# Token stages moved into the tower's block, four streams in two laps, and a first convolution over 128 rows

**Profiler page.** One profiled execution on the slowest core, in us unless ns is written; L12 is line 12 of the kernel. 1 busy time (PEld: TensorE's weight loads), 2 busy tenths in 40 slices (PEclk: granted clock), 3 DMA queues, 4 the chain that ended last, 5 costly groups with the idle time before them and its releaser, 6 DMA issues. The chain is left out here.

```text
span 3246.4 us, 69653 instructions
## 1 busy us (share of the span) xinstructions
PE 2750.5 (85%) x26194; PEld 1773.9 (55%) x26194; DVE 1466.3 (45%) x2754; ACT 1098.6 (34%) x1772; POOL 516.7 (16%) x855
## 2 busy tenths in 40 slices
PE   6989899889898998999898989998989476666667
PEld 4647465556465655555565556565645244444444
DVE  3435353234354432344444324444543256565656
ACT  1324243523242344233333433333335322222222
POOL 1121221111221221121222111122121100000000
PEclk8989899969899989898999887999999788888888
DMA  6444443443445333435353245353532100000000
GB/s 157 94 118 108 130 103 101 82 113 88 129 103 137 95 96 74 129 88 139 93 143 105 72 81 129 81 149 104 134 118 48 53 4 4 3 4 3 4 0 3
DMA packets 177077, 277.51 MB, mean 85 GB/s; under 512 B 84497, under 2 KB 106529, under 8 KB 167025
## 3 DMA queue, kind: packets, MB, share of 16 engines
q1 hardware_dynamic: 89328, 197.16, 23.8%
q0 software_dynamic: 87424, 75.99, 9.7%
HBM read 113.23 MB, written 85.98 MB: 61 GB/s over the span
## 5 line engine op out<-in xcount | busy, mean ns | idle before, releaser
L401 PEld LDWEIGHTS z_bank<-pix_t,UT 80*128 80x128 f32 x4096 | 573.6, 207 | 154.6 <-issue 120.8
L401 PE MATMUL z_bank<-pix_t,UT 80*128 80x128 f32 x4096 | 605.1, 295 | 60.3 <-DMA UT<-VS 60.3
L450 ACT ACTIVATE X<-z_bank,conv_b 128x512 f32<-128x512 f32 x512 | 351.9, 687 | 820.8 <-PE z_bank L401 820.8
L513 DVE COPY XT<-p_bank 128x512 f32<-128x512 f32 x384 | 264.5, 691 | 623.9 <-PE p_bank L408 623.9
L286 POOL DMA_DIRECT2D T<-U x384 | 246.9, 643 | 1082.9 <-ACT U L457 1035.6
L390 PE MATMUL z_bank<-XS,conv_r 128*128 128x512 f32 x1152 | 386.4, 445 | 16.8 <-ACT X L450 16.8
L413 PE MATMUL r_bank<-XT,rows_c 128*80 128x512 f32 x768 | 394.8, 602 | 1.9 <-DVE XT L513 1.9
L447 ACT ACTIVATE VS<-h_bank 128x512 f32<-128x512 f32 x320 | 175.3, 594 | 557.0 <-PE h_bank L381 550.0
L493 DVE TENSOR_TENSOR XS<-X,XS 128x512 fp32r<-128x512 f32 (+1 forms) x512 | 352.8, 689 | 17.6
L408 PEld LDWEIGHTS p_bank<-ident,X 128*128 128x128 f32 x1536 | 201.3, 147 | 188.7 <-issue 188.7
L491 DVE CAST XS<-X 128x512 fp32r<-128x512 f32 (+1 forms) x512 | 214.7, 419 | 174.4 <-PE z_bank L390 173.9
(11 more groups left out here) (178 smaller groups left out, 2330.9 us busy)
## 6 DMA issues: line engine op xcount, KB each, us to landing
vd<-VS SPq DMA_DIRECT2D x320, 256.0 KB, 2.7
UT<-vd SPq DMA_DIRECT2D x112, 640.0 KB
T<-U POOLq DMA_DIRECT2D x384, 160.0 KB, 4.7
W<-in_spec_w SPq DMA_DIRECT2D x128, 200.0 KB, 10.0
UT<-VS POOLq DMA_DIRECT2D x320, 32.0 KB, 3.2
XP<-in_x_pix SPq DMA_DIRECT2D x4, 1024.0 KB, 10.4
X<-in_x_planes SPq DMA_DIRECT2D x16, 256.0 KB, 9.5
tok<-Y POOLq DMA_DIRECT2D x128, 8.0 KB, 1.9
```

The source lines that it names most:

```text
L401: mm = pe.matmul(zb[:, 128 * r:128 * r + 128], UT[:, a % 2, r, 128 * b:128 * b + 128], pix_t[:, :], start=False, stop=(r == 3))
L450: act.activation(X[:, b, 4 * a:4 * a + 4, :], z_banks[Z_AT[stage] % 2][:, :].rearrange("p (r w) -> p r w", r=4), ACT.Gelu, bias=conv_b[:, ...
L513: copy = dve.tensor_copy(XT[:, a % 2, :, 128 * b:128 * b + 128], bank[:, :].rearrange("p (r n) -> p r n", r=4))
```

**Timings so far.**

| | before |
|---|---|
| median of 3 runs | 3249.94 us (3239.38 to 3261.39) |
| profiled execution | 3248.41 us, span 3246.4 us |
| TensorE busy | 2750.5 us (85%) |
| VectorE busy | 1466.3 us (45%) |
| ScalarE busy | 1098.6 us (34%) |
| GpSimd busy | 516.7 us (16%) |
| mean granted TensorE clock | 0.891 |

**Task.**

```python
# tower: 4 layers, 20 x 20 modes, 32 channels
x = coords @ fc0_w + fc0_b
for sw, cw, cb in layers:
    x1 = spectral_conv(x, sw)          # rfft2, mix channels per mode, irfft2
    x2 = einsum("bchw,oc->bohw", x, cw) + cb
    x = gelu(x1 + x2)
h = gelu(x @ fc1_w + fc1_b) @ fc2_w + fc2_b          # (64, 64, 64): image, row, column
# tokens: 4096 rows of 64 channels
h = h + linear_attention(layernorm(h))   # elu(q)+1, elu(k)+1, 8 heads, layernorms, two-layer MLP
h = h + hard_moe(layernorm(h))           # 32 experts of 16 hidden units, the best one taken
h = h + attention(layernorm(h))          # 8 heads, softmax over the 64 rows of an image
h = h + soft_moe(layernorm(h))           # 256 hidden units, 8 experts, the best one, scaled by its probability
```

**Change tried.** Both programs now stand in one block. The weights of the token stages are loaded by SyncE after its last tower load, the first rows when half of the tower's results are stored. GpSimd zeroes the six buffers that need zeros in each quarter, when the last layer's spectral part has left them; they share their room with tower buffers. The token stages have four streams with one bank of each kind, in two laps; part of their buffers share one `stage` tile. The first convolution's weights and data are padded with zeros to 128 rows, for which VectorE zeroes XS at the start of each quarter.

```diff
 def tower(nc, ctx, room, block, d, tok, ident, eps, zeroed_buffers):
...
@@ gpsimd, in each quarter after the layers
+            for slot in range(V_SLOTS):
+                for left in (vs_out[slot], first_out[slot]):
+                    pool.wait_ge(left, (q + 1) * (LAYERS * 16 * MODES // V_SLOTS))
+            pool.sem_inc(pool_begun, 1)
+            for b in zeroed_buffers:
+                full = tuple(slice(None) for _ in b.shape)
+                pool.memset(b[full], 0.0).then_inc(zeroed, 1)
+            pool.wait_ge(zeroed, (q + 1) * len(zeroed_buffers))
@@ tensor
                         if layer == 0:
-                            lhs, rhs = conv0_w[:, weight, :], rhs[0:16]
+                            lhs = conv0_w[:, weight, :]
@@ vector
+        dve.memset(conv0_w[:, :, :].bitcast(F32), 0.0).then_inc(cleared, 1)
...
                     if layer == 0:
+                        dve.wait_ge(xs_cleared, q + 1)
...
+                if kind == "coord_rows" and a == 0:
+
+                    dve.memset(XS[:, :, :, :].bitcast(F32), 0.0).then_inc(xs_cleared, 1)
@@ tokens
-TILES = IMAGES * HEIGHT // 128 // QUARTERS
-STREAMS = 2
+LAPS = 2
+TILES = IMAGES * HEIGHT // 128 // LAPS
+STREAMS = 4
...
-D_BANKS, A_BANKS = 2, 2
+D_BANKS, A_BANKS = 1, 1
...
-    block = ctx.enter_context(nc.Block())
     @block.sync
     def _(sp):
-        for s in range(S2):
-            sp.dma_start(rows_in[:, s, :, :], tok_v[0, :, s, :, :]).then_inc(rows_read[s], 16)
         for dst, src in loads:
             full = tuple(slice(None) for _ in dst.shape)
             sp.dma_start(dst[full], src).then_inc(weights_in, 16)
-        with sp.Fori(0, QUARTERS - 1) as c:
+        sp.wait_ge(y_stored, TOWER_STORES // 2)
+        sp.wait_ge(z_filled, TOWER_UNITS - GROUPS)
+        for s in range(S2):
+            sp.dma_start(rows_in[:, s, :, :], tok_v[0, :, s, :, :]).then_inc(rows_read[s], 16)
+        sp.wait_ge(y_stored, TOWER_STORES)
+        with sp.Fori(0, LAPS - 1) as c:
...
     @block.tensor
     def _(pe):
         pe.wait_ge(weights_in, 16 * len(loads))
-        pe.wait_ge(t_ready, READY)
-        pe.wait_ge(cleared, 4)
+        pe.wait_ge(zeroed, QUARTERS * len(zeroed_buffers))
...
     @block.vector
     def _(dve):
-        for zero in (Q[:, :, :], KV[:, :, :, :, :], K4[:, :, :, :, :], gwT[:, :, :]):
-            dve.memset(zero, 0.0).then_inc(cleared, 1)
-        dve.wait_ge(cleared, 4)
+        dve.wait_ge(zeroed, QUARTERS * len(zeroed_buffers))
         dve.wait_ge(weights_in, 16 * len(loads))
-        dve.wait_ge(t_ready, READY)
...
 def program(nc, d, out):
...
+        block = ctx.enter_context(nc.Block(no_gpsimd_drain=True))
+
+        with ExitStack() as room:
+            zeroed_buffers = [room.enter_context(nc.sbuf_tensor(name, [128, STREAMS] + shape, F32)) for name, shape in
+                              (("V", [TS, 2, 128]), ("KV", [TS, 2, 128]), ("K4", [2 * TS, 2, 64]), ("Q", [NT]), ("cat", [TS, 2 * C]),
+                               ("gwT", [128]))]
+        with ExitStack() as room:
+            tower_sems = tower(nc, ctx, room, block, d, tok, ident, eps, zeroed_buffers)
+        with ExitStack() as room:
+            tokens(nc, ctx, room, block, d, tok.rearrange("b (s c) -> (b s) c", c=C), out.rearrange("b s c -> (b s) c"),
+                   ident, eps, zeroed_buffers, tower_sems)
```

More of the change, by code:

```diff
@@ L1 @@
+import math
 from contextlib import ExitStack
@@ L28 @@
 WIDE = 96
+LN_EPS = 1e-5
 def tower_stages():
@@ L145, in fourier_tables, with tower @@
             "pix_t": pix_t.reshape(80, 128).astype(f)}
-def tower(nc, ctx, d, tok):
+def tower(nc, ctx, room, block, d, tok, ident, eps, zeroed_buffers):
     def sb(name, shape):
-        return ctx.enter_context(nc.sbuf_tensor(name, shape, F32))
+        return room.enter_context(nc.sbuf_tensor(name, shape, F32))
     def sem(name):
         return ctx.enter_context(nc.semaphore(name))
-    X = sb("X", [128, GROUPS, 32, 2 * WIDTH])
     T = sb("T", [128, MODES, 512])
+    S = sb("S", [128, 2, QIMG, 32])
+    GT = sb("GT", [128, 2, 512])
     VS = sb("VS", [128, V_SLOTS, 512])
-    UT = sb("UT", [80, 2, 4, 512])
-    U = sb("U", [80, 4, 512])
-    XT = sb("XT", [128, 2, 4, 512])
+    U = sb("U", [128, 4, 512])
     W = sb("W", [128, PAIRS, KXM * CH])
     XP = sb("XP", [128, GROUPS, J, 128])
[L165 to L171, removed]
     rows_c, spec_c = sb("rows_c", [128, WIDE]), sb("spec_c", [128, 2, 2, WIDE])
-    spec_t, cols_t, pix_t = sb("spec_t", [128, 64]), sb("cols_t", [128, 128]), sb("pix_t", [80, 128])
-    ident = sb("ident", [128, 128])
-    conv_b = sb("conv_b", [128, LAYERS])
+    spec_t, cols_t = sb("spec_t", [128, 64]), sb("cols_t", [128, 128])
     lift_w = sb("lift_w", [MODES * J, KYQ, 128])
     lift_t = sb("lift_t", [128, 16])
+    conv0_w = room.enter_context(nc.sbuf_tensor("conv0_w", [128, 2, 128], F32R))
+    UT = sb("UT", [80, 2, 4, 512])
+    Y = sb("Y", [128, 2, 512])
+    X = sb("X", [128, GROUPS, 32, 2 * WIDTH])
+    XT = sb("XT", [128, 2, 4, 512])
+    XS = room.enter_context(nc.sbuf_tensor("XS", [128, 2, 2, 512], F32R))
+    conv_r = room.enter_context(nc.sbuf_tensor("conv_r", [128, 2, LAYERS * 128], F32R))
+    pix_t = sb("pix_t", [80, 128])
+    conv_b = sb("conv_b", [128, LAYERS])
     fc1_w, fc1_b = sb("fc1_w", [128, 128]), sb("fc1_b", [128, 1])
@@ L184, in tower @@
     conv_w = H[:, 0, :]
[L186 to L189, removed]
+    z_banks = [room.enter_context(nc.psum_tensor(f"z_bank{i}", [128, 512], F32)) for i in range(2)]
+    h_banks = [room.enter_context(nc.psum_tensor(f"h_bank{i}", [128, 512], F32)) for i in range(2)]
+    p_banks = [room.enter_context(nc.psum_tensor(f"p_bank{i}", [128, 512], F32)) for i in range(2)]
+    r_banks = [room.enter_context(nc.psum_tensor(f"r_bank{i}", [128, 512], F32)) for i in range(2)]
     consts_in, coords_in, planes_in, weights_in = sem("consts_in"), sem("coords_in"), sem("planes_in"), sem("weights_in")
     cleared, ident_made, split_weights = sem("cleared"), sem("ident_made"), sem("split_weights")
+    xs_cleared = sem("xs_cleared")
     conv0_filled, conv0_made = sem("conv0_filled"), sem("conv0_made")
@@ L204, in tower @@
     pool_begun = sem("pool_begun")
+    zeroed = sem("zeroed")
     y_stored, y_free = sem("y_stored"), sem("y_free")
@@ L269, in _ @@
                            base=0, pattern=[[-1, 128]], channel_multiplier=1).then_inc(ident_made, 1)
+        pool.memset(eps[:, :], LN_EPS).then_inc(ident_made, 1)
         for slots, count in ((p_emptied, 2), (z_emptied, 2), (h_emptied, 2), (mix_emptied, 2), (rows_emptied, 2),
@@ L285, in _ @@
                         pool.sem_inc(pool_begun, 1)
-                        pool.dma_start(T[16 * v + r:16 * v + 16:4, :, :], U[:, r, :]).then_inc(u_out[r], 16)
+                        pool.dma_start(T[16 * v + r:16 * v + 16:4, :, :], U[0:80, r, :]).then_inc(u_out[r], 16)
+            for slot in range(V_SLOTS):
[6 more added lines that the diff above has]
+            pool.wait_ge(zeroed, (q + 1) * len(zeroed_buffers))
             for u in range(UNITS):
@@ L298, in _ @@
         pe.wait_ge(consts_in, 16 * len(const_loads))
-        pe.wait_ge(ident_made, 2)
-        pe.wait_ge(cleared, 2)
+        pe.wait_ge(ident_made, 3)
+        pe.wait_ge(cleared, 3)
         pe.matmul(z_banks[0][0:16, 0:128], lift_t[:, :], conv_w[:, 0:128], start=True, stop=True).then_inc(conv0_filled, 1)
@@ L435, in _ @@
         act.wait_ge(consts_in, 16 * len(const_loads))
+        act.wait_ge(ident_made, 3)
         with act.Fori(0, QUARTERS) as q:
@@ L456, in _ @@
                         act.wait_ge(u_out[b], (q * FORWARD + layer) * (16 * UNITS) + 16 * a)
-                    act.activation(U[:, b, :], r_banks[ROWS_AT[stage] % 2][0:80, :], ACT.Copy).then_inc(rows_emptied, 1)
+                    act.activation(U[0:80, b, :], r_banks[ROWS_AT[stage] % 2][0:80, :], ACT.Copy).then_inc(rows_emptied, 1)
                 elif kind == "fc1":
@@ L467, in _ @@
             dve.memset(bank[:, :], 0.0).then_inc(cleared, 1)
+        dve.memset(conv0_w[:, :, :].bitcast(F32), 0.0).then_inc(cleared, 1)
+        dve.wait_ge(cleared, 3)
         dve.wait_ge(consts_in, 16 * len(const_loads))
@@ L472, in _ @@
         dve.wait_ge(conv0_filled, 1)
-        dve.tensor_copy(conv0_w[:, 0, :], z_banks[0][0:16, 0:128]).then_inc(conv0_made, 1)
+        dve.tensor_copy(conv0_w[0:16, 0, :], z_banks[0][0:16, 0:128]).then_inc(conv0_made, 1)
         dve.wait_ge(conv0_made, 1)
-        dve.tensor_tensor(conv0_w[:, 1, :], z_banks[0][0:16, 0:128], conv0_w[:, 0, :], ALU.subtract).then_inc(conv0_made, 1)
+        dve.tensor_tensor(conv0_w[0:16, 1, :], z_banks[0][0:16, 0:128], conv0_w[0:16, 0, :], ALU.subtract).then_inc(conv0_made, 1)
         with dve.Fori(0, QUARTERS) as q:
@@ L520, in _ @@
                 copy.then_inc(p_emptied, 1)
-TILES = IMAGES * HEIGHT // 128 // QUARTERS
-STREAMS = 2
+    return z_filled, zeroed, y_stored
+TOWER_UNITS = QUARTERS * Z_USES
+TOWER_STORES = QUARTERS * UNITS * 4 * 16
+LAPS = 2
```

(97 more changed lines are left out.)

**Estimate beforehand.** It took the token stages as bound by alternation of TensorE and VectorE. Seam minus 31, token stages minus 46, layer 0 minus 20, added costs plus 10: about minus 87 us, giving 3160 us, range 3095 to 3220.

**After the run.** New time over old: 0.9519, so faster.

The changed kernel takes 3092.31 us (median of 4 runs, 3088.29 to 3096.62), against 3247.21 us before (median of 4 runs): the ratio is 0.9519, with a 95% interval from 0.9482 to 0.9555.

The account below looks back on a forecast made before the run.

Parts of the forecast that it names:

- The step that failed: Tower's first convolution, layer 0: 128 rows may give back some 5 us in each quarter, minus 20 us.
- The clock, as forecast: Layer 0: TensorE fully busy at a granted clock of 0.56, layer 1 at 0.98 in the like place.
- The forecast's condition: Layer 0's first convolution: if 16 rows hold the clock down, 128 rows may give back time, minus 20 us.
- The seam: Between the two programs: zeros and weights put in place in the last layer remove nearly all waiting, minus 31 us.
- The token stages: Last 667 us: four streams in two laps shrink fixed latency, minus 46 us over two laps.
- the fixed latency: Lap start to outer products: 22 us for four streams against two times 17.6; about 10 us more at smaller hand-overs.
- The rival for a slower end: Token stages: single banks cost 10%, plus 67 us; zeros delay last layers 15 us; near 3315 us; slower chance 0.05.
- The added costs: Zeros on GpSimd, some 15 us a quarter mostly beside other work, and an XS memset: plus 10 us.

**Why the prediction was right in direction and too small.**

The main cause of the outcome, a gain of 155 us, is three gains of which one was badly mis-sized: layer 0's first convolution on 128 rows shortened the tower by 72 us, four streams in two laps shortened the token stages by 55 us, and the join of the two programs removed 30 us.

- **The step that failed: that 128 rows "may give back some 5 us in each quarter", 20 us in all.** They gave 18 us in each quarter, 72 in all: layer 0's four z stretches took 444.6 us before and 372.2 us after. With 16 rows put back alone the changed kernel took 3176.69 us, and layer 0's stretches 441 us; with 128 rows alone the kernel before took 3185.5 us instead of 3252.44 us. The forecast took its 5 us from no row: it had looked at one 20 us window of layer 0, at a granted clock of 0.56. The lengths of the stretches stood in the trace of the kernel before: 110 to 115 us in layer 0, where layers 1 and 2 took 91 to 93 us for the same 32 units.
- **More than half of that was not in the forecast at all.** Even at a granted clock of 1.00 a unit, one of the 32 steps of a stretch, took 3.27 us with 16 rows and 2.89 us with 128, in one kernel that had both. The convolution's matmuls were no longer than with 128 rows (0.96 and 0.94 us for three); its weight loads, and those of the z matmuls behind it, no longer ran ahead under the matmuls before them. With the convolution on 80 rows a unit took 2.89 us, on 64 rows 3.27 us: the loss does not follow the number of rows, but is all there at 16 and 64 rows beside neighbours on 128 and 80, and absent at 80. By layer 0's stretches, 16 to 80 rows is worth 44 us (444.6 to 400.2), though the clock was at half for nearly as long (some 120 and 103 us). From 80 to 128 rows, where a unit at the full clock is equally long and the time at half clock falls to 30 us, it is 28 us (400.2 to 372.2). Each of these two is the difference of single executions.
- **The clock, as forecast, but longer.** In the second quarter before, the granted clock was at 0.50 from 699 to 737 us, in which TensorE was busy for 37.1 of 38 us; the other quarters had some 27 us of it. The change had 1.00 some 10 us after that stretch began, and 7 us in the others. The forecast's condition, that 16 rows hold the clock down, was met: with the rows alone changed, in either kernel, the time at half clock changed with them. The 28 us from 80 to 128 rows are this part, against 20 forecast.
- **The seam, from the tower's last copy of Y to the first token reduction: right.** Forecast 31 us, measured 30.4: 32.4 us before and 1.9 us after. With weights and zeros in place in the last layer, hardly a wait is left.
- **The token stages: right, a little low.** Forecast 46 us, measured 55. With two streams in four laps put back alone the kernel took 3149.6 us and its token stages 667.5 us, as long as before. The mechanism was the fixed latency, as forecast: by the first matmul of each phase, one lap of four streams against two of two streams saves 7.8 us from the first reduction to the outer products (20.4 against 2 x 14.1 us), 7.5 us from there to the transposes ahead of the first block's MLP (catT), 3.7 us to those ahead of the router (routeT), 2.0 us from the last block's transposes (ffnT) to its second matmuls (ffn2), and 8.3 us from there into the next lap. From routeT to ffnT it saves nothing (153.1 against 152.2 us): there, in all but one phase, TensorE or VectorE was busy for nine tenths of the time or more already. To the outer products the forecast had 13 us a lap, so too much; elsewhere it had 10 us, where 20 came: the hand-overs behind the outer products and the laps' ends were set too low.
- **The rival for a slower end did not come.** It had single banks cost 10% of a lap and the zeros 15 us in each last layer. One bank for each stream was not tried by itself; from the attention scores to ffnT a lap takes 65.1 us for four streams against 2 x 32.0, about 1 us more. The zeros took GpSimd 15 us in the last layer, and its stretches stayed at 105 to 108 us. The 3315 us of this rival cannot be added up from its terms: 3250 plus 67 and four times 15 is 3377, and 3326 with the gains of the seam and of layer 0 taken off.
- **The added costs were too high:** 10 us forecast, and all that lies outside layer 0's stretches, the seam and the token stages adds up to 2.3 us.

**What to carry to other kernels.**

Compare the lengths of like stretches before sizing what a slow one may give back: the same 32 units took some 18 us more in one layer than in the next, and that difference was the gain. Here matmuls on 16 rows among matmuls on 128 and 80 cost more than their own time, in the clock and in the weight loads around them, so padding with zeros paid even though it adds work. More streams gave back latency at the hand-overs and laps' ends, and nothing in phases where one engine was nearly full already.

**What the runs showed of the hardware that I had not expected.**

- At a granted clock of 1.00, 16 or 64 rows in one matmul group of a unit cost 0.38 us a unit (3.27 against 2.89 us) beside neighbours on 128 and 80 rows; 80 rows cost nothing. The weight loads show it: with 128 rows they ran under the matmuls before them, with 16 or 64 they began only at the start of their own matmuls, after an idle time of 0.17 us (the convolution) and 0.36 us (the z matmuls behind it). By the Trainium skill, page TensorEngine Tiling (Array Packing), section Tiling Modes, a change of the tiling mode drains TensorE; which mode a matmul on these row counts runs in, no run here shows.
- With the convolution on 16 rows the granted clock stayed at 0.50, the lower of its two levels (1.2 GHz), for 38 us in which TensorE was busy for 37.1 (699 to 737 us of the kernel before), and for some 27 us in each of the other quarters' layer 0; with 128 rows for 7 to 10 us. With 80 rows it stayed there for 24 to 26 us, and layer 0's stretches were still 7 us longer each than with 128. With 128 rows in only the first half of each stretch, and 16 in the second, the four stretches had 29 us of it together, against 30 with 128 rows throughout. The rows that brought the clock back sooner hold only zeros, in data and in weights.
